# Spreading an attention stage's projections in pieces, stacking Q and K through DRAM, and weighing two key tiles in one visit

## The chip, the cores and the metric

One core of a Trainium2 chip runs the whole program. The metric is the device time of one execution in microseconds (us). The core has a matrix engine (PE, with its weight loads as PEld), a vector engine (DVE), a scalar engine (ACT), a general engine (POOL) and a queue that issues transfers (SP). Each has its own list of instructions, worked off in order; they wait for one another through semaphores.

## What is computed

```
x = x + tanh(g_xattn) * cross_attention(layernorm(x), ctx_768)   # 16 heads of 32, clip, softmax over 512 keys
x = x + tanh(g_ffn)   * moe(layernorm(x))                        # 8 experts, top 1, capacity 1.5 x tokens / 8, gelu
```

x is 8 x 512 x 512, ctx_768 is 8 x 512 x 384, all in FP32. Cross attention projects Q from x and K and V from ctx_768, takes softmax(clip(q k^T / sqrt(32))) v for each head and multiplies by Wo. The mixture sends each token to the expert with the largest logit; an expert has 512 x 2048 and 2048 x 512 weights, and 768 places.

## The kernel before

Four parts follow one another: `attention` (the stage that the change is mostly in), `projection` (Wo and the logits), `routing` (indices by expert), and `experts`. FP32 products are made in FP32R halves: a value is split in a high part (ACT reads the PSUM bank and writes it) and a low part (DVE reads the bank and subtracts the high one), and a product is the three terms low-high, high-low, high-high. Only the product with the probabilities is done in plain FP32.

**Steps.** `attention` is one software pipeline over 512 steps s and a tail of 30. A batch (8) has 4 groups g of 4 heads; a group has 16 tiles, one step each, so a batch has 64 steps. PE does in step s: the score tile of step s (L361, 128 queries x 512 keys, K=96, into one of two `score_bank`s), the turned score tile of step s-22 (L372, keys x queries, K=97: row 97 of the operands takes the shift off, into one of two `turn_bank`s), and then the rest. DVE takes the row maximum of each score tile (L525); PE may write a score bank again only when the maximum of two steps before is done (L360). ACT takes the exponent of each turned tile (L461) into `prob`, POOL clips four of them at once (L294). Sixteen maxima of a group make its shift: PE turns them (fill "m", one step after the group's last), DVE bounds them in three instructions (L499 to L504), and SP writes 8 KB to DRAM and reads it back into row 97 of the Q stack (`lay_shift`); the group's first turned tile, six steps later, waits for it.

**Visits.** Every fourth step `weigh` (L375) multiplies the four heads of one key tile: four strips of 32 columns of PE, side by side, make `att_bank` (L386) and then, with ones, `sum_bank` (L389), 8 instructions each. Before, a visit falls on the steps with s mod 4 = 2. When the four key tiles of a group are in, DVE normalises (L527 to L537, four instructions, in the step behind the visit), and SP stores the result. The pipeline keeps `QUADS` = 3 probability buffers.

**Fills.** What makes the next operands is called a fill: "x" and "c" (four transposes each, of the normalised x and of the context, 4 and 3 a batch), "q" and "k" (12 and 9 matmuls into one `proj_bank`, 4 each a batch), "v" (18 matmuls of 256 columns, 4 a batch). `PLAN` (L113) is a hand-written list: step within the batch, kind, number, batches ahead. All matmuls of a fill are issued behind that step's tile and visit. ACT makes the high part in the same step (`read`), DVE the low one (`low`, after the step's row maximum). For a fill q or k, SP then copies the high part twice and the low part once into the stack of its group (`stack`, three steps later): 3 parts x 4 heads = 12 transfers of 64 KB from SBUF to SBUF. There are three stacks of each kind, and the first score tile of a group waits for both of its own. The layer normalisation of the next batch is a list of DVE steps too (L574 to L581).

**Experts.** PE works for each expert through four chunks c: `up` (L1210) and, one chunk behind, `down` (L1227), over only the row tiles (`banks`) that are filled, which PE reads as a number and branches on (L1253 to L1259), so the code of an expert stands four times. The rows of the next expert are turned by 8 x 3 transposes (`turn`, L1181) between the banks of the last `down`; each pair waits for ACT and DVE to have split the pair before (L1190).

## Time and profile before

| | us |
|---|---|
| three timed runs | 2166.54, 2170.56 (median), 2172.81 |
| the profiled execution | 2169.52, span 2167.8 |
| PE busy | 1897.9 (88% of the span) |
| DVE busy | 1224.3 (56%) |
| ACT, POOL busy | 739.2 (34%), 478.8 (22%) |
| first score tile to last visit's end | 49.1 to 994.7 |
| experts | 1225 to 2168 |
| TensorE clock granted, mean | 0.933 |

The span is what the profile shows between its first and last instruction. The attention stage is 44% of it and the experts another 43%. PE's granted clock is a share of 2.4 GHz and is either 1 or 0.5 at a time; a mean below 1 tells how much of a stretch was at half.

### The profile page before, as it was taken

The page shows a single profiled execution, that of the slowest core. Times are in us where ns is not written, and L with a number is a line of the kernel's source. Part 1 is how long each engine was busy: PE and PEld are TensorE (multiplying, and loading weights), DVE is VectorE, ACT ScalarE, POOL GpSimd, SP SyncE. Part 2 cuts the span into 40 slices and gives each one's busy share as a digit, 9 for nine tenths or more (in the row PEclk, how much of TensorE's full clock was granted, in tenths as well). Part 3 has the DMA queues.
Part 4 walks back from the last instruction along what each step waited for, and adds up shares of the span by engine and source line. Part 5 has one row for each costly group of instructions (what it writes and reads, how often), then busy time and mean ns, then how long its engine had stood idle before and what let it go on. Part 6 is the DMA issues. An engine that isn't in the chain of part 4 may idle for free. (4 is left out here: it accounts for less than half of the span.)

```text
span 2167.8 us, 27583 instructions
## 1 busy us (share of the span) xinstructions
PE 1897.9 (88%) x10318; PEld 1363.1 (63%) x10318; DVE 1224.3 (56%) x2040; ACT 739.2 (34%) x1395; POOL 478.8 (22%) x295
## 2 busy tenths in 40 slices
PE   3889989898989898986897489998999899989797
PEld 2545444444555444533654388888988898878786
DVE  3565757575656565555895444645464546464522
ACT  2243434344444333332221133333333333333320
POOL 1122222222222222234342120303030302030101
PEclk8899999999999998987999599999999999999899
DMA  5232323232322322214331463323223322323210
GB/s 170 59 103 69 93 64 92 63 102 69 82 82 67 92 66 61 69 40 180 121 117 60 88 225 126 130 83 126 83 98 113 112 96 89 126 90 118 75 36 29
DMA packets 132991, 203.97 MB, mean 94 GB/s; under 512 B 40263, under 2 KB 44871, under 8 KB 132816
## 3 DMA queue, kind: packets, MB, share of 16 engines
q1 hardware_dynamic: 122960, 172.44, 26.4%
q0 software_dynamic: 9888, 29.48, 4.0%
q8 instruction: 107, 1.75, 0.4%
q14 instruction: 36, 0.29, 0.0%
HBM read 126.02 MB, written 38.08 MB: 76 GB/s over the span
## 5 line engine op out<-in xcount | busy, mean ns | idle before, releaser
L525 DVE TENSOR_REDUCE top<-score_bank 128x1 f32<-128x512 f32 x512 | 337.7, 683 | 202.8 <-PE score_bank L361 201.8
L294 POOL TENSOR_SCALAR prob<-prob 128x2048 f32<-128x2048 f32 x128 | 242.6, 1896 | 723.3 <-ACT prob L461 723.3
L461 ACT ACTIVATE prob<-turn_bank 128x512 f32<-128x512 f32 x512 | 290.9, 596 | 282.5 <-PE turn_bank L372 278.2
L361 PE MATMUL score_bank<-ks,qs 96*128 96x512 f32 x512 | 244.7, 480 | 101.8 <-DVE top L525 56.1
L1316 ACT ACTIVATE gel<-up_bank,b1s 128x384 f32<-128x384 f32 x256 | 149.1, 582 | 410.9 <-PE up_bank L1210 389.3
L361 PEld LDWEIGHTS score_bank<-ks,qs 96*128 96x128 f32 x512 | 101.6, 199 | 251.2 <-DVE top L525 141.8
L1408 DVE CAST hh<-gel 128x768 fp32r<-128x768 f32 x128 | 71.9, 562 | 297.3 <-ACT gel L1316 296.2
L1210 PE MATMUL up_bank<-gTh,w1l 128*128 128x256 f32 (+1 forms) x1024 | 187.1, 305 | 51.0 <-issue 38.7
L372 PE MATMUL turn_bank<-qs,ks 97*128 97x512 f32 x512 | 214.3, 421 | 4.9 <-ACT prob L461 2.5
L1210 PEld LDWEIGHTS up_bank<-gTh,w1l 128*128 128x128 f32 x1024 | 158.1, 194 | 56.5 <-issue 41.2
L1166 POOL DMA_INDIRECT out<-res,idx_s x48 | 48.2, 1005 | 626.7 <-DVE res L1394 618.1
L1210 PE MATMUL up_bank<-gTh,w1h 128*128 128x256 f32 (+1 forms) x1024 | 184.4, 303 | 1.5 <-issue 1.5
L1210 PE MATMUL up_bank<-gTl,w1h 128*128 128x256 f32 (+1 forms) x1024 | 185.1, 303 | 0.0
L1227 PE MATMUL ey_bank<-w2h,hl 128*128 128x512 f32 x576 | 159.6, 398 | 0.0
L1227 PE MATMUL ey_bank<-w2l,hh 128*128 128x512 f32 x576 | 157.7, 395 | 0.0
L1227 PE MATMUL ey_bank<-w2h,hh 128*128 128x512 f32 x576 | 157.6, 395 | 0.0
L1210 PEld LDWEIGHTS up_bank<-gTh,w1h 128*128 128x128 f32 x1024 | 156.5, 193 | 1.7 <-issue 1.7
L1210 PEld LDWEIGHTS up_bank<-gTl,w1h 128*128 128x128 f32 x1024 | 156.8, 193 | 0.0
L386 PE MATMUL att_bank<-prob,v 128*32 128x512 f32 x1024 | 153.5, 674 | 1.4 <-POOL prob L294 0.8
L389 PE MATMUL sum_bank<-prob,ones 128*32 128x512 f32 x1024 | 146.2, 645 | 0.0
L1160 POOL DMA_INDIRECT xg<-rows_dram,idx_g x48 | 101.0, 2104 | 197.2 <-DVE res L1387 150.5
L1227 PEld LDWEIGHTS ey_bank<-w2h,hh 128*128 128x128 f32 x576 | 108.0, 188 | 26.4
(197 smaller groups left out, 2642.9 us busy)
## 6 DMA issues: line engine op xcount, KB each, us to landing
w1s<-in_L_ffn_w SPq DMA_DIRECT2D x32, 1024.0 KB, 5.0
w2s<-in_L_ffn_w SPq DMA_DIRECT2D x32, 1024.0 KB, 5.2
qs<-qh SPq DMA_DIRECT2D x256, 64.0 KB, 2.0
ks<-kh SPq DMA_DIRECT2D x256, 64.0 KB, 2.0
xn<-in_x SPq DMA_DIRECT2D x8, 1024.0 KB, 6.1
qs<-ql SPq DMA_DIRECT2D x128, 64.0 KB, 2.0
ks<-kl SPq DMA_DIRECT2D x128, 64.0 KB, 2.0
attn_dram<-att SPq DMA_DIRECT2D x32, 256.0 KB, 2.3
```

The costliest lines, as they stand in the source:

```text
L294: pool.tensor_scalar(prob[n % QUADS][:], prob[n % QUADS][:], 1.0, EXP_FLOOR, ALU.min, ALU.max).then_inc(clipped, 1)
L361: pe.matmul(score_bank[s % 2][:], qs[g % SLOTS][0:R3, j, t * P:(t + 1) * P], ks[g % SLOTS][0:R3, j, :], start=True, stop=True).then_inc(sc ...
L372: pe.matmul(turn_bank[u % 2][:], ks[g % SLOTS][:, j, k * P:(k + 1) * P], qs[g % SLOTS][:, j, :], start=True, stop=True).then_inc(turn_full, 1)
L386: pe.matmul(att_bank[j * D:(j + 1) * D, :], v[:, k, h * D:(h + 1) * D], prob[n % QUADS][:, j, :], start=(k == 0), stop=(k == T - 1))
L389: last = pe.matmul(sum_bank[j * D:(j + 1) * D, :], ones[:, 0:D], prob[n % QUADS][:, j, :], start=(k == 0), stop=(k == T - 1))
L461: act.activation(prob[n % QUADS][:, j, :], turn_bank[u % 2][:], ACT.Exp).then_inc(exp_done, 1)
L525: dve.tensor_reduce(top[g % 2][:, n:n + 1], score_bank[s % 2][:], AX_X, ALU.max).then_inc(top_done, 1)
L1160: pool.indirect_dma_start(xg[:, k, :], None, rows_dram, bass.IndirectOffsetOnAxis(ap=idx_g[:, k:k + 1], axis=0), bounds_check=N, oob_is_er ...
L1210: last = pe.matmul(up_bank[n % 2][:, 0:width], w[:, k, f * P:(f + 1) * P], t[:, k, half * HALF:half * HALF + width], start=(i == 0 and k = ...
L1227: last = pe.matmul(y_bank[k][:], h[:, f, k * P:(k + 1) * P], w[:, f, :], start=(c == 0 and i == 0 and f == 0), stop=(c == CH - 1 and i == ...
L1316: act.activation(gel[f % 2][:, half * HALF:(half + 1) * HALF], up_bank[n % 2][:, 0:HALF], ACT.Gelu, bias=b1s[:, c * FT + f:c * FT + f + 1] ...
L1408: dve.tensor_copy(hh[s][:, f, :], gel[f % 2][:]).then_inc(hh_done, 1)
```

## The change

- `PLAN` now gives every fill of q, k and v several steps (q and k three pieces, v two), each piece a third of the matmuls (one term) or a half; q3 and k3 move ahead of v2 and v3; x and c stand on single steps 37 to 45. All pieces but the last leave the bank open.
- DVE makes a fill's low part one step later, behind the next row maximum; the layer normalisation's steps move from 22 to 35 to 9 to 32, POOL's from 28 to 16.
- `stack` is replaced: SP writes the high and the low part whole (256 KB each) into DRAM (`write_parts`, one step after the fill), and later (`read_at`: four steps after the fill, or when the stack is free, if that is later) reads the stack back by three transfers of 256 KB, 32 partitions x 4 heads x 2 KB each.
- `weigh` handles two key tiles in one visit, in the steps with s mod 8 = 2, ordered att, att, sum, sum; `QUADS` is 4.
- In `experts` the turns for the next expert stand in the `down` of chunk 2, no longer in that of chunk 3.

```diff
-    SLOTS, QUADS = 3, 3
-    STACK = 3 * HG * 16
+    SLOTS, QUADS = 3, 4
+    STACK = 3 * 16
...
-    PLAN = [(2, "q", 1, 0), (4, "k", 1, 0), (8, "v", 1, 0), (18, "q", 2, 0), (20, "k", 2, 0), (26, "v", 2, 0), (29, "v", 3, 0)]
-    PLAN += [(34, "q", 3, 0), (36, "k", 3, 0)] + [(38 + c, "x", c, 1) for c in range(CT)] + [(42 + c, "c", c, 1) for c in range(CKT)]
-    PLAN += [(50, "q", 0, 1), (52, "k", 0, 1), (60, "v", 0, 1)]
+    PLAN = [((0, 1, 3), "q", 1, 0), ((4, 5, 7), "k", 1, 0), ((11, 13), "v", 1, 0)]
+    PLAN += [((16, 17, 19), "q", 2, 0), ((20, 21, 23), "k", 2, 0), ((24, 25, 27), "q", 3, 0), ((28, 29, 31), "k", 3, 0)]
+    PLAN += [((32, 33), "v", 2, 0), ((35, 36), "v", 3, 0)]
+    PLAN += [((s,), "x", c, 1) for c, s in enumerate((37, 39, 40, 41))] + [((s,), "c", c, 1) for c, s in enumerate((43, 44, 45))]
+    PLAN += [((47, 48, 49), "q", 0, 1), ((51, 52, 53), "k", 0, 1), ((60, 61), "v", 0, 1)]
...
+            write_at.setdefault(s + 1 if s >= 0 else s, []).append(i)
+            read_at.setdefault(max(s + 4, (g - SLOTS + 1) * GT + TURN) if s >= 0 else s, []).append(i)
...
+            def write_parts(i):
+                kind = FILLS[i][1]
+                high, low, written = (qh, ql, q_written) if kind == "q" else (kh, kl, k_written)
+                sp.wait_ge(fill_high, highs(i))
+                sp.dma_start(parts_dram[kind][0], f32(high[:])).then_inc(written, 16)
+                sp.wait_ge(fill_low, lows(i))
+                sp.dma_start(parts_dram[kind][1], f32(low[:])).then_inc(written, 16)
...
-                for part in ((0, 1) if kind == "q" else (0, 2)):
-                    for j in range(HG):
-                        sp.dma_start(f32(stacked[slot][part * D:(part + 1) * D, j, :]), f32(high[j * D:(j + 1) * D, :])).then_inc(done[slot], 16)
...
+                sp.wait_ge(written, 32 * (g + 1))
+                for k, part in enumerate((0, 0, 1) if kind == "q" else (0, 1, 0)):
+                    sp.dma_start(f32(stacked[slot][k * D:(k + 1) * D, :, :]),
+                                 parts_dram[kind][part].rearrange("(j p) s -> p j s", p=D)).then_inc(done[slot], 16)
...
-                pe.wait_ge(clipped, n + 1)
+                pe.wait_ge(clipped, n + 2)
...
+                for k in (k0, k0 + 1):
+                    for j in range(HG):
+                        h = g % CT * HG + j
+                        pe.matmul(att_bank[j * D:(j + 1) * D, :], v[:, k, h * D:(h + 1) * D], prob[(g * T + k) % QUADS][:, j, :],
+                                  start=(k == 0), stop=(k == T - 1))
+                for k in (k0, k0 + 1):
+                    for j in range(HG):
+                        last = pe.matmul(sum_bank[j * D:(j + 1) * D, :], ones[:, 0:D], prob[(g * T + k) % QUADS][:, j, :],
+                                         start=(k == 0), stop=(k == T - 1))
+                last.then_inc(weighed, 2)
...
-                if 0 <= u < TILES and u % HG == HG - 1:
-                    weigh(u // HG)
-                for i in at_step.get(s, []):
-                    fill(i)
+                if 0 <= u < TILES and u % (2 * HG) == 2 * HG - 1:
+                    weigh(u // HG - 1)
+                for i, part, parts in parts_at.get(s, []):
+                    fill(i, part, parts)
...
-                for i in at_step.get(s, []):
+                for i in at_step.get(s if s < 0 else s - 1, []) if s else []:
...
-                down(e, 2, banks)
-                down(e, 3, banks, more)
+                down(e, 2, banks, more)
+                down(e, 3, banks)
```

## Rows read from the trace of the kernel before

**Rows 1.** Windows, five batches: length, busy PE, PEld, DVE, ACT, POOL; clock, DMA share, GB/s.
```profile
126.07:706.67 580.60, 526.47 (x2860) 285.51 (x2860) 369.96 (x625) 237.24 (x470) 157.56 (x90) 0.94 0.30 80
```

**Rows 2.** Timeline of SP, the loads of xn: start, length in us; first and last of six.
```profile
126.07 0.59 SPq L269 DMA_DIRECT2D xn<-in_x  x1
...
706.67 0.59 SPq L269 DMA_DIRECT2D xn<-in_x  x1
```

**Rows 3.** Timeline of PE, one visit of the strips between two steps.
```profile
403.20 0.40 PE L361 MATMUL score_bank<-ks,qs 96*128 96x512 f32 x1
...
403.76 1.06 PE L386 MATMUL att_bank<-prob,v 128*32 128x512 f32 x8
404.65 1.04 PE L389 MATMUL sum_bank<-prob,ones 128*32 128x512 f32 x8
405.62 0.50 PE L361 MATMUL score_bank<-ks,qs 96*128 96x512 f32 x1
405.96 0.40 PE L372 MATMUL turn_bank<-qs,ks 97*128 97x512 f32 x1
```

**Rows 4.** Timeline of PE, pieces of projections: four matmuls of Q, three of V.
```profile
407.02 0.52 PE L347 MATMUL proj_bank<-wvl,cTh 128*128 128x256 f32 x3
407.37 0.52 PE L347 MATMUL proj_bank<-wvh,cTh 128*128 128x256 f32 x3
...
425.54 1.10 PE L334 MATMUL proj_bank<-xTl,wqh 128*128 128x512 f32 x4
426.47 1.10 PE L334 MATMUL proj_bank<-xTh,wqh 128*128 128x512 f32 x4
```

**Rows 5.** Groups by line and shape; busy us, mean ns | idle before: transposes of x; the shift.
```profile
L504 DVE TENSOR_SCALAR shift<-over 16x128 fp32r<-16x128 f32 x32 | 45.5, 1422 | 1.1
...
L325 PE MATMUL proj_bank<-ident,xn 128*128 128x128 f32 x128 | 21.5, 297 | 20.6 <-DVE xn L489 17.3 <-DVE xTl L508 3.1
```

**Rows 6.** Timeline, a normalisation on DVE, and the PE row that waits for what follows it.
```profile
412.23 0.69 DVE L525 TENSOR_REDUCE top<-score_bank 128x1 f32<-128x512 f32 x1 [1.70 <-PE score_bank L361]
412.83 0.71 DVE L529 STREAM_TRANSPOSE sumT<-sum_bank 128x512 f32<-128x512 f32 x1
...
415.22 1.28 DVE L525 TENSOR_REDUCE top<-score_bank 128x1 f32<-128x512 f32 x2
415.95 0.79 PE L361 MATMUL score_bank<-ks,qs 96*128 96x512 f32 x1 [2.25 <-DVE top L525]
```

**Rows 7.** Timeline, a score and the row maximum that reads it.
```profile
434.70 0.50 PE L361 MATMUL score_bank<-ks,qs 96*128 96x512 f32 x1 [0.18 <-DVE top L525]
435.16 0.68 DVE L525 TENSOR_REDUCE top<-score_bank 128x1 f32<-128x512 f32 x1
```

**Rows 8.** Timeline, the checksum of NaN on DVE, once in a batch.
```profile
460.31 1.77 DVE L571 TENSOR_TENSOR nan_acc<-qsum,ksum 128x4 f32<-128x4 f32 x1
```

**Rows 9.** Timeline, last copies of a K stack on SP, and the next first score.
```profile
503.77 2.49 SPq L244 DMA_DIRECT2D ks<-kl  x4
507.81 0.59 PE L361 MATMUL score_bank<-ks,qs 96*128 96x512 f32 x1 [2.50 <-issue]
```

**Rows 10.** DMA issues: count, KB of one, median us from issue to landing.
```profile
ks<-kl SPq DMA_DIRECT2D x128, 64.0 KB, 2.0
...
attn_dram<-att SPq DMA_DIRECT2D x32, 256.0 KB, 2.3
```

**Rows 11.** Instructions of single lines (ns min/median/max), and PE rows: starts of experts.
```profile
L1253 PEldq COMPARE_BRANCH  x1: 4867/4867/4867, 1468.2 to 1468.2; - x1
1473.34 1.62 PE L1210 MATMUL up_bank<-gTh,w1l 128*128 128x384 f32 x4 [6.46 <-issue]
...
L1259 PEldq COMPARE_BRANCH  x1: 3369/3369/3369, 1587.1 to 1587.1; - x1
1590.95 0.71 PE L1210 MATMUL up_bank<-gTh,w1l 128*128 128x256 f32 x4 [0.20 <-issue]
2019.20 1.62 PE L1210 MATMUL up_bank<-gTh,w1l 128*128 128x384 f32 x4 [13.54 <-issue]
```

More of the change, by code:

```diff
@@ L274, in _ @@
                         lay_shift(n)
-                for i in at_step.get(s if s < 3 else s - 3, []) if s < 0 or s > 2 else []:
-                    if FILLS[i][1] in "qk":
-                        stack(i)
+                for i in write_at.get(s, []):
+                    write_parts(i)
+                for i in read_at.get(s, []):
+                    stack(i)
                 u = s - TURN - WEIGH - NORM - 1
@@ L301, in _ @@
             for s in range(LAST):
-                if s % BT == 28 and s // BT + 1 < B:
+                if s % BT == 16 and s // BT + 1 < B:
                     deviation(s // BT + 1)
@@ L309, in _, with fill @@
         def _(pe):
-            def fill(i):
+            def fill(i, part, parts):
                 _, kind, n, b = FILLS[i]
                 bank = proj_bank[i % 2]
-                if i >= 2:
+                if part == 0 and i >= 2:
                     if FILLS[i - 2][1] == "v":
@@ L327, in fill @@
                     wh, wl, th, tl, tiles = (wqh, wql, xTh, xTl, CT) if kind == "q" else (wkh, wkl, cTh, cTl, CKT)
-                    if n == 0:
+                    if n == 0 and part == 0:
                         pe.wait_ge(fill_low, lows(place["x", CT - 1, b] if kind == "q" else place["c", CKT - 1, b]))
@@ L331, in fill @@
                         pe.wait_ge(w_low, 2 if kind == "q" else 3)
-                    for k, (w, t) in enumerate(((wl, th), (wh, tl), (wh, th))):
+                    for k in range(part * 3 // parts, (part + 1) * 3 // parts):
+                        w, t = ((wl, th), (wh, tl), (wh, th))[k]
                         for c in range(tiles):
@@ L338, in fill @@
                     cols = slice(half * C // 2, (half + 1) * C // 2)
-                    if n == 0:
+                    if n == 0 and part == 0:
                         pe.wait_ge(fill_low, lows(place["c", CKT - 1, b]))
@@ L342, in fill @@
                         pe.wait_ge(w_low, 4)
-                    for j in range(2):
+                    for j in range(part * 2 // parts, (part + 1) * 2 // parts):
                         keys = slice((t0 + j) * P, (t0 + j + 1) * P)
@@ L351, in fill @@
                     last = pe.transpose(bank[0:GT, 0:P], top[n % 2][:], ident[:])
-                last.then_inc(fill_full, 1)
+                if part == parts - 1:
+                    last.then_inc(fill_full, 1)
             def score(s):
@@ L383, in weigh @@
                         pe.wait_ge(att_done, g)
-                for j in range(HG):
-                    h = g % CT * HG + j
-                    pe.matmul(att_bank[j * D:(j + 1) * D, :], v[:, k, h * D:(h + 1) * D], prob[n % QUADS][:, j, :],
-                              start=(k == 0), stop=(k == T - 1))
-                for j in range(HG):
-                    last = pe.matmul(sum_bank[j * D:(j + 1) * D, :], ones[:, 0:D], prob[n % QUADS][:, j, :],
-                                     start=(k == 0), stop=(k == T - 1))
-                last.then_inc(weighed, 1)
+                for k in (k0, k0 + 1):
[8 more added lines that the diff above has]
+                last.then_inc(weighed, 2)
             pe.wait_ge(keep["made"], MADE)
@@ L455, in _ @@
                     n, j = u // HG, u % HG
-                    if j == 0 and n < QUADS:
+                    if j == 0 and n < 3:
                         act.wait_ge(w_low, 2 + n)
@@ L1233, in down @@
                         last.then_inc(down_done, 1)
-                    if more and c == CH - 1:
+                    if more and c == CH - 2:
                         i = banks.index(k)
```

45 lines of the change are left out of this document (25 added, 20 removed).

## The prediction, made before the changed kernel was run

> **What bounds the kernel now.** Read first the busy shares by slice: PE is nearly full in the attention stage and in the experts, and nothing of the change touches what lies between. Then the windows view [rows 1]: over five batches of the attention stage PE is busy 0.91, DVE 0.64, the clock is 0.94. No engine is full, so the timeline must show where PE stands still. SP's loads of xn come once a batch, so a batch of 64 steps takes (706.67 - 126.07) / 5 = 116.1 us [rows 2]. PE's own work in it is less. A step without extras is two matmuls, 0.47 us: 403.20 is followed by the turned tile, and the strips would have begun at 403.67. The visit of the strips holds the next score back from 403.67 to 405.62, and that score is 0.10 longer than usual to the next instruction (0.34 for 0.235): 2.05 us [rows 3]. Four matmuls of Q take 0.93, three of V 0.35 [rows 4], so a Q fill is 2.80, K (9 matmuls) 2.10, V 2.10. Transposes of x keep PE busy 21.5 / 32 = 0.67 a fill, of which I take 0.47 as time on the path, the rest is the pipelined end [rows 5]. A batch: 64 x 0.47 + 16 x 2.05 + 4 x (2.80 + 2.10 + 2.10) + 7 x 0.47 + 4 x 0.15 = 94.8 us. The other 21 us are waits and half clock.
>
> The waits have three kinds. (1) PE may be at most two score tiles ahead of DVE. After the normalisation on DVE the next row maxima are late, and PE, which has nothing but two short steps then, waits 2.25 us [rows 6]; that comes in three of four groups, and the half clock follows it (the 0.79 score in the same row). While a whole Q fill or a visit runs, DVE in its turn has no tile and idles. (2) Between fills the steps go at DVE's pace, about 0.6 instead of 0.47. (3) At the start of a group PE waits for the K stack: its last copies are issued until 506.26, and the first score runs at 507.81 after 2.50 us of waiting [rows 9]; SP issues 24 copies of about 0.62 for a Q and K stack, 15 us.
>
> **Strips, two key tiles in one visit.** Rows 3 split a visit: 0.09 before it, 0.88 for the first eight instructions, 0.97 to the next score, 0.10 in it. Doubled, I take 0.09 + 3 x 0.88 + 0.97 + 0.10 = 3.80 against 4.10, so 0.30 saved, 2.4 us a batch. Bounds: nothing saved, if accumulating in the same bank costs at each of the two inner borders what the outer edges cost; at most 0.31, if only edges count. What it costs: DVE idles longer in one piece (3.7 us, of which it can fill two row maxima), and after it eight steps come without a visit, so more of them run at DVE's pace. With no projections between, that would lose: a pair takes 8.5 us for eight steps, two single visits 8.3. It pays only with the pieces between.
>
> **The pieces.** I follow PE and DVE through each span of eight steps, from the score behind a visit to the score behind the next. PE: 0.47 a step, 0.10 in the first, the pieces (Q 0.93, K 0.70, V 1.06, x or c 0.47), 3.70 for the visit. DVE: a row maximum starts 0.46 after its score and takes 0.68 [rows 7], in a row 0.6 to 0.64; the other operations on 512 columns the same 0.6; normalisation 415.22 - 412.83 = 2.39 [rows 6]; the shift's three instructions 1.42 + 0.6 [rows 5]; the NaN checksum 1.7 once [rows 8]. Score s waits for row maximum s-2.
>
> Steps 3 to 10: PE 7.56 + 3.03, DVE shorter, 10.8. Steps 11 to 18: V, two of Q, the normalisation and layer statistics on DVE. Score 14 waits for row maximum 12, at 1.14 + 2.39 + 0.6 + 0.6 = 4.7, PE would have come at 3.6; after that DVE's pace until 16; 13.8. Steps 19 to 26: pure PE, 7.56 + 4.9 = 12.5. Steps 27 to 34: three of K, one of Q, two of V, with the normalisation beside them (wait 0.4), 14.8. Steps 35 to 42: 11.6. Steps 43 to 50: the worst; low parts of c come behind the normalisation, the bank of c2 is free only at 4.8, wait 2.3; 14.3. Steps 51 to 58: 10.8. Steps 59 to 66: 12.6. Sum 101.2 us. PE's own work is 92.4 of it. To this I add 1.6 for the clock: 0.94 in rows 1 is 12% of the time at half, 14 us a batch, which costs at most 7; it follows the long waits, and as these shrink I let a quarter stay. So 102.8 against 116.1: 13.3 a batch.
>
> **Stacks through DRAM.** SP issues 5 transfers instead of 12 a stack. The path of the tightest one, k1: piece at step 7 ends at 5.5 us (from score 3), high part 6.5, low part behind row maximum 8 at 7.3, written and landed 0.6 + 2.3 later [rows 10] at 10.2, three reads issued to 12.0, landed at 14.5. A landing of 256 KB from DRAM into 32 partitions is in no row: nearest below, 64 KB between SBUF's partitions, 2.0; above, 256 KB to DRAM, 2.3 [rows 10]; I take 2.5 and up to 6 for the range. Score 16 is due at 10.8 + 6.6 = 17.4, so 2.9 us are spare; k2, q3 and k3, and the next k0 have 3.6 or more. The 2.5 us wait of rows 9 goes, which the 101.2 contain; late next is DVE. Behind SP's waits stand the shift of a group and the store of its result. In the steps 17, 33, 49 and 1 nothing is queued ahead of the shift but work whose semaphores are up; the low part one step later costs the shift 0.7 to 2.0 us of the visit's time, and it still lands 1 us or more before its turned tile. Cover gone, a late shift stalls a group by what it is late.
>
> The Trainium skill, "DMA: Bandwidth & Descriptors" (where the 2 us go), says that completion dominates a transfer and can take surprisingly long when HBM is the target; that speaks against two passages through DRAM. The 2.3 us for 256 KB in rows 10 show no such delay here.
>
> Four buffers: a quad may be overwritten four steps after its visit, as before, so nothing. ACT and POOL have the same work; the visit's last clip is due five steps after its exponent, as before.
>
> **Whole stage.** Head, first score to the xn load at 126.07, 77 us now [rows 2]: no visits until step 34, there DVE and PE have 20 us each for 18 steps, and two waits for K remain: I get 57, so 20 saved. Six periods 6 x 13.3 = 80. From there to the last score 10 (the last batch makes no operands for a next one; those steps go at DVE's pace). The tail loses 2, as both last key tiles wait for the last clip. 108 us.
>
> **Experts.** Where the next expert runs other code than the one before, the sequencer of PE fetches it at the branches: 3.37 out of the old, 4.87 into the new, and PE stands 6.46 us at 1473.34; three such starts (6.3 to 6.5) and one of 13.54 [rows 11]. The branch is reached only when the last turns' wait for DVE is over, 8.24 + 0.2 - 6.46 = 2.0 us ahead of PE's end. With the turns in chunk 2, no wait stands in the last `down`, and the sequencer runs ahead as far as its queue allows. At 1587.1 it was ahead by the 18 matmuls that ran to 1590.75 [rows 11]; 17 or 18 `down` matmuls are 4.1 us. Saved 4.1 - 2.0 = 2.1 at three starts, 3.6 and a wait of 0.9 for turns at the fourth: 11 us. Bounds: 0 (the branch waits for PE to drain) and 28 (all of 8.4 us is covered four times). DVE and ACT are done with chunk 3 some 4 us after its `up`, in the second bank of the `down` that gets the turns, so these don't wait.
>
> The Trainium skill, "TensorE: Matmul & The Clock Gate" (its table), gives PE's queue a depth of 64. That would be 32 pairs of load and matmul, 7.5 us, an estimate from that page, and the waits at the three starts would nearly vanish: 14 us less than my forecast. The trace shows no lead above 18 pairs.
>
> **Sum.** The profiled execution took 2169.5 (span 2167.8), 1 below the median of the timed runs. 2169.5 - 108 - 11 = 2050.5; I give 5 back for short waits that a path doesn't see, and forecast 2056 for the median.
>
> **The rivals.**
> - Banks, not pieces, decide: the extra operations of DVE fall between row maxima in nearly every step of the spans that are at DVE's pace, and the long visit starves it. For: two score banks are a short lead, and 64% of DVE's time now is made during PE's short steps. Against: in four of eight spans PE's sum is the larger by 1.5 us or more. A batch would be 109 instead of 103: 2056 + 8 x 6 = 2104. Chance 0.16.
> - PE's sequencer runs further ahead in a plain `down` than any row shows, and 8.4 us of each start are covered: 4 x 4.3 = 17 more, 2039. Chance 0.06.
> - Slower: the way through DRAM is late. Place: the first score of each of 31 groups, which waits for K. Price: what it lands behind the due time. Up to 3 us more than my 7.2 from low part to stack nothing happens; to lose all of the 114 us it must be 3.7 us a group later still, thus 14 us for the way. At 15 us it would be 2056 + 31 x 4.9 = 2208. For: one transfer in flight behind another on a busy queue, xn's 1 MB among them. Against: DMA is busy 0.30 [rows 1]. Chance 0.06.
> - The change does nothing net: savings of PE's time end in the same waits. 2169, chance 0.02. It would need a PE that stands still 10 us more a batch than my path has, with no row to carry it.
>
> Forecast 0.70, its own range 2030 to 2085. Range 2028 to 2112. A difference of 0.3% (6.5 us) is about what can be told from none here. Faster 0.92, same 0.02, slower 0.06.
>
> **What would show it.** The loads of xn 101 to 105 us apart; in the visit 16 instructions in 1.75 to 1.8 us for each of the two products; no wait above 1.5 us at score 14, one near 2 at step 45; first scores of groups that wait for nothing but DVE; DVE above 0.70 busy in five batches, PE about 0.93 to 0.95; the starts of experts at 4 us and 10 instead of 6.4 and 13.5. It is wrong if PE's rows are released by a DMA of qs or ks, if score rows wait for row maxima all through a span, or if the clock of the stage falls below 0.94.

## The result, and the profile after

| | before | after |
|---|---|---|
| median of the timed runs, us | 2171.68 (4 runs) | 2093.11 (4 runs, 2083.68 to 2101.42) |
| ratio, 95% interval | | 0.9639, 0.9588 to 0.9689 |
| profiled execution, span | 2169.52, 2167.8 | 2088.45, 2086.7 |
| first score tile starts | 49.05 | 46.33 |
| score 0 to score 64 | 108.8 | 98.5 |
| six batches, score 64 to 448 | 698.6 (116.4 each) | 645.0 (107.5 each) |
| score 448 to 511 | 107.3 | 98.3 |
| last score to last instruction of the last visit | 30.3 | 35.6 |
| from there to the first `down` of the experts | 288.9 | 289.2 |
| first to last `down` | 871.8 | 860.7 |

The change is faster by 3.6%. 2056 was forecast, so 37 us of the gain did not come; the time lies inside the range (2028 to 2112) and above the likeliest case's own range (2030 to 2085). The parts in the table are differences of start times in the two traces. They add up to the 81.1 us between the two profiled executions: 2.72 before the first score, 10.3, 53.6, 9.0, a tail longer by 5.3, 0.3 lost between, 11.1 in the experts.

First the windows of the kernel after over four batches, in the columns of [rows 1], and the first and the last of its six loads of xn, which answer to [rows 2].

```profile
110.03:540.23 430.20, 397.05 (x2289) 242.39 (x2289) 276.70 (x501) 193.33 (x376) 126.05 (x73) 0.96 0.46 126
```
```profile
110.03 0.40 SPq L288 DMA_DIRECT2D xn<-in_x  x1
...
647.16 0.40 SPq L288 DMA_DIRECT2D xn<-in_x  x1
```

A batch now takes (647.16 - 110.03) / 5 = 107.4 us; 101 to 105 was forecast. PE is busy 397.05 / 430.20 = 0.92 (0.93 to 0.95 forecast), DVE 0.64 (above 0.70 forecast), and the clock rose from 0.94 to 0.96. DMA went from a share of 0.30 to 0.46: the operands pass twice. The batch and the shares of PE and DVE thus miss their forecasts, all in the same direction: PE still stands still or runs at half clock more than the path by hand had it.

The visit of two key tiles on PE, which answers to [rows 3]:

```profile
509.20 0.40 PE L383 MATMUL score_bank<-ks,qs 96*128 96x512 f32 x1
...
509.76 1.92 PE L409 MATMUL att_bank<-prob,v 128*32 128x512 f32 x16
511.50 1.90 PE L413 MATMUL sum_bank<-prob,ones 128*32 128x512 f32 x16
513.33 0.50 PE L383 MATMUL score_bank<-ks,qs 96*128 96x512 f32 x1
```

The next score would have begun at 509.20 + 0.47 = 509.67; it begins at 513.33, and is 0.10 longer: 3.76 us, where 3.80 was forecast and two single visits cost 4.10: 0.34 saved, against 0.30. The sixteen instructions take 1.74 (511.50 - 509.76) and 1.83. That step of the sum was sized right.

What the visit does to DVE is seen right behind it. PE's rows, the scores of steps 30 and 31 of the same batch, and then DVE's of the same time and POOL's clip; this is the case of [rows 6].

```profile
517.60 0.50 PE L383 MATMUL score_bank<-ks,qs 96*128 96x512 f32 x1 [0.27 <-DVE top L549]
...
520.51 0.80 PE L383 MATMUL score_bank<-ks,qs 96*128 96x512 f32 x1 [2.18 <-DVE top L549]
...
521.52 1.49 PE L355 MATMUL proj_bank<-cTh,wkh 128*128 128x512 f32 x3
```
```profile
513.87 0.69 DVE L549 TENSOR_REDUCE top<-score_bank 128x1 f32<-128x512 f32 x1 [3.54 <-PE score_bank L383]
514.48 0.71 DVE L553 STREAM_TRANSPOSE sumT<-sum_bank 128x512 f32<-128x512 f32 x1
...
516.86 0.68 DVE L549 TENSOR_REDUCE top<-score_bank 128x1 f32<-128x512 f32 x1
517.46 0.74 DVE L537 SCALAR_TENSOR_TENSOR ql<-proj_bank,bqT,qh 128x512 fp32r<-128x512 f32 x1
518.12 1.14 DVE L72 TENSOR_TENSOR tmp<-r 128x4 f32<-128x4 f32 x1
...
519.69 0.16 DVE L78 TENSOR_TENSOR rs<-r,tmp 128x4 f32<-128x4 f32 x1
519.77 0.68 DVE L549 TENSOR_REDUCE top<-score_bank 128x1 f32<-128x512 f32 x1
```
```profile
517.35 1.89 POOL L314 TENSOR_SCALAR prob<-prob 128x2048 f32<-128x2048 f32 x1 [6.31 <-ACT prob L485]
```

DVE (first row) stood idle for 3.54 us during the visit. Then the normalisation (514.48 to 516.86), one row maximum, a low part, and the layer-norm's four small operations on 128 x 4 keep it busy until the next row maximum at 519.77. PE runs out of banks and waits 2.18 us, and behind the wait comes half clock: the granted clock is 1.00 over the visit (509 to 513) and 0.50 from 520.51 to 523.00, the tile takes 0.80 for 0.50, the three K matmuls 1.49 for 0.86. The prediction's path had a wait of 0.4 in this span.

PE's waits in the attention stage, by line and releaser: us in total, times, the longest. Before:

```profile
PE score_bank L361 <- DVE top L525: 56.1, 53, 2.9
PE score_bank L361 <- issue: 23.9, 12, 3.5
PE score_bank L361 <- DMA ks<-kl: 17.1, 2, 13.4
```

The waits without a named cause ("issue") stand at the first scores of groups; they are gone in the last experiment below, whose only change is the way through DRAM, so they count as waits for the stacks. And after:

```profile
PE score_bank L383 <- DVE top L549: 39.8, 48, 2.4
PE score_bank L383 <- DMA ks<-parts_k: 18.9, 6, 9.0
PE proj_bank L345 <- DVE cTl L534: 16.2, 7, 2.3
...
PE att_bank L409 <- POOL prob L314: 2.7, 1, 2.7
```

The waits for K at first scores fell from 41.0 (23.9 + 17.1) to 18.9 us. Without the very first score, which waits 13.4 before and 9.0 after, it is 27.6 and 9.9. Behind these 9.9 are five first scores that are still released by a transfer of `ks`, which the prediction had named as a sign of being wrong. The waits for row maxima fell much less, and 16 us of waits for the low part of c at step 45 are new: seven of 2.3 each, forecast as one of 2.3 a batch.

The stacks, in the page's columns (count, KB of one, us from issue to landing), answer to [rows 10]; below them SP's timeline around one K stack (start, length of the issue).

```profile
qs<-parts_q SPq DMA_DIRECT2D x96, 256.0 KB, 4.1
ks<-parts_k SPq DMA_DIRECT2D x96, 256.0 KB, 4.9
...
parts_q<-ql SPq DMA_DIRECT2D x32, 256.0 KB, 2.1
...
parts_k<-kl SPq DMA_DIRECT2D x32, 256.0 KB, 4.5
```
```profile
371.79 1.28 SPq L262 DMA_DIRECT2D qs<-parts_q  x3
...
373.62 0.40 SPq L251 DMA_DIRECT2D parts_k<-kl  x1
379.52 1.27 SPq L262 DMA_DIRECT2D ks<-parts_k  x3
```

A landing out of DRAM takes 4.1 to 4.9 us (medians), not the 2.5 that I took (6 was the bound), and the write of K's low part, issued right behind Q's three reads, takes 4.5 where Q's takes 2.1. Here the low part is issued at 373.62 and lands at 379.45, 5.8 us later, and only then are the reads issued. Their last lands at 384.84, and score 16 starts at 384.93. In this group the way from the end of the low part (373.59) to the stack is 11.3 us; in the eight groups that stand at this place it is 10.2 to 11.9, where the prediction took 7.2.

The starts of experts, which answer to [rows 11]: the first of the two branches (ns min/median/max, start) and PE's rows.

```profile
L1278 PEldq COMPARE_BRANCH  x1: 3467/3467/3467, 1392.4 to 1392.4; - x1
```
```profile
1395.61 1.10 PE L1251 MATMUL ey_bank<-w2h,hh 128*128 128x512 f32 x4
1400.94 1.30 PE L1234 MATMUL up_bank<-gTh,w1l 128*128 128x384 f32 x3 [4.24 <-issue]
...
1937.42 1.62 PE L1234 MATMUL up_bank<-gTh,w1l 128*128 128x384 f32 x4 [9.22 <-issue]
```

The first branch is reached at 1392.4, and PE works until 1395.61 + 1.10 = 1396.71: 4.3 us ahead, where 4.1 was forecast; it is 4.3 at the three other starts too, each time with 17 matmuls still to start. The second branch, into the new code, takes 4.75 from 1395.9, to 1400.7. The four starts take 4.24, 4.67, 4.89 and 9.22 us.

### The profile page after: what moved, and what is told of

It reads as the page before. It is cut to its first block and busy times, and to the rows that moved or that the text cites. A ratio compares the mean times of both kernels' runs of the same rounds, so it can differ in the third digit from the quotient of the medians.

```text
span 2086.7 us, 27134 instructions
## 1 busy us (share of the span) xinstructions
PE 1851.4 (89%) x10318; PEld 1389.2 (67%) x10318; DVE 1190.2 (57%) x2040; ACT 745.3 (36%) x1395; POOL 478.0 (23%) x295
## 3 DMA queue, kind: packets, MB, share of 16 engines
q1 hardware_dynamic: 132176, 205.97, 32.8%
q8 instruction: 106, 1.74, 0.4%
## 5 line engine op out<-in xcount | busy, mean ns | idle before, releaser
L549 DVE TENSOR_REDUCE top<-score_bank 128x1 f32<-128x512 f32 x512 | 344.5, 686 | 308.0 <-PE score_bank L383 306.7
L485 ACT ACTIVATE prob<-turn_bank 128x512 f32<-128x512 f32 x512 | 299.1, 599 | 410.0 <-PE turn_bank L394 406.8
L383 PE MATMUL score_bank<-ks,qs 96*128 96x512 f32 x512 | 235.4, 461 | 60.3 <-DVE top L549 39.8
L1184 POOL DMA_INDIRECT xg<-rows_dram,idx_g x48 | 101.0, 2104 | 220.1 <-DVE res L1411 173.5
L409 PE MATMUL att_bank<-prob,v 128*32 128x512 f32 x1024 | 128.1, 619 | 2.7 <-POOL prob L314 2.7
L1251 PEld LDWEIGHTS ey_bank<-w2l,hh 128*128 128x128 f32 x576 | 108.0, 188 | 26.4
```

The lines of the kernel that those rows point to most:

```text
L383: pe.matmul(score_bank[s % 2][:], qs[g % SLOTS][0:R3, j, t * P:(t + 1) * P], ks[g % SLOTS][0:R3, j, :], start=True, stop=True).then_inc(sc ...
L409: pe.matmul(att_bank[j * D:(j + 1) * D, :], v[:, k, h * D:(h + 1) * D], prob[(g * T + k) % QUADS][:, j, :], start=(k == 0), stop=(k == T - 1))
L485: act.activation(prob[n % QUADS][:, j, :], turn_bank[u % 2][:], ACT.Exp).then_inc(exp_done, 1)
L549: dve.tensor_reduce(top[g % 2][:, n:n + 1], score_bank[s % 2][:], AX_X, ALU.max).then_inc(top_done, 1)
L1184: pool.indirect_dma_start(xg[:, k, :], None, rows_dram, bass.IndirectOffsetOnAxis(ap=idx_g[:, k:k + 1], axis=0), bounds_check=N, oob_is_er ...
L1251: last = pe.matmul(y_bank[k][:], h[:, f, k * P:(k + 1) * P], w[:, f, :], start=(c == 0 and i == 0 and f == 0), stop=(c == CH - 1 and i == ...
```

## The experiments

All times are medians in us; each kernel was timed beside the kernel before (2169.5 to 2172.7 in the four groups of runs), and a ratio is to that. "Whole change" is the kernel after, 2093.1; the interval of its ratio is 11 us to either side, so differences of 18 or 20 from it are known only roughly.

**Turns.** One part undone: the turns back in the last chunk.

```diff
-                    if more and c == CH - 2:
+                    if more and c == CH - 1:
...
-                down(e, 2, banks, more)
-                down(e, 3, banks)
+                down(e, 2, banks)
+                down(e, 3, banks, more)
```

> The changed kernel (2093 us) with one part undone: the turns for the next expert stand in the down of the last chunk again. Theory: the branch fetches are covered less, so the starts of experts wait 6.4 us three times and 13.5 once instead of 4.2 to 4.9 and 9.2: 11 us more, 2104. Rival: the time comes back elsewhere (DVE, which finishes an expert earlier in the changed kernel, is what sets the next start): less than 4 us more, 2093 to 2097.

Measured 2105.67, ratio 0.968 (0.9641 to 0.9718). The turns' move is worth 12.6 us. The starts are again about those of before: 6.51, 6.87, 6.95 and 13.4.

**Pieces undone, pairs kept.** `PLAN` with the steps of before, one step a fill.

```diff
-    PLAN = [((0, 1, 3), "q", 1, 0), ((4, 5, 7), "k", 1, 0), ((11, 13), "v", 1, 0)]
...
+    PLAN = [((2,), "q", 1, 0), ((4,), "k", 1, 0), ((8,), "v", 1, 0), ((18,), "q", 2, 0), ((20,), "k", 2, 0), ((26,), "v", 2, 0), ((29,), "v", 3, 0)]
...
```

> The changed kernel with each projection in one piece again, on the old steps; pair visits, four buffers, stacks through DRAM, low parts one step later stay. Theory: pairing alone brings only 2.4 us a batch and loses most of it to steps at DVE's pace, and the waits behind the normalisation (2.2 us, three a batch) return: a batch near 113 instead of 107.5, 2093 + 7.5 x 5.3 = 2133. Rival: the gain is in the strips and the stacks, not the pieces: 2093 to 2100.

Measured 2182.61, ratio 1.0043 (1.0027 to 1.0059): without the pieces nothing of the change is left, and 2133 was expected. Its waits for row maxima nearly doubled against the whole change, and of each batch 22.2 us are at half clock, against 8.5:

```profile
PE score_bank L381 <- DVE top L547: 77.1, 87, 2.8
```

**Pairs undone, pieces kept.** `weigh` with one key tile every fourth step; four buffers stay.

```diff
-                pe.wait_ge(clipped, n + 2)
+                pe.wait_ge(clipped, n + 1)
...
-                for k in (k0, k0 + 1):
+                for k in (k0,):
...
-                last.then_inc(weighed, 2)
+                last.then_inc(weighed, 1)
...
-                if 0 <= u < TILES and u % (2 * HG) == 2 * HG - 1:
-                    weigh(u // HG - 1)
+                if 0 <= u < TILES and u % HG == HG - 1:
+                    weigh(u // HG)
```

> The changed kernel with one key tile a visit, every four steps, as before; the pieces and all else stay. Theory: 64 more visits' edges of 0.30 us are paid, 19 us, and some 6 come back because DVE idles in shorter pieces: 2106. Rival (the double visit starves DVE, and is what kept the batch at 107.5 instead of the forecast 102.8): faster than 2093, about 2075.

Measured 2051.02, ratio 0.9443 (0.9405 to 0.948): the pair visit loses 42 us. Even the rival had only 2075. The same place as above, PE in this kernel (the scores of steps 29 to 31 of batch 4, and the visit of step 30):

```profile
496.37 0.40 PE L383 MATMUL score_bank<-ks,qs 96*128 96x512 f32 x1
...
497.95 0.50 PE L383 MATMUL score_bank<-ks,qs 96*128 96x512 f32 x1 [0.26 <-DVE top L549]
...
498.61 1.06 PE L409 MATMUL att_bank<-prob,v 128*32 128x512 f32 x8
499.49 1.04 PE L413 MATMUL sum_bank<-prob,ones 128*32 128x512 f32 x8
500.87 0.50 PE L383 MATMUL score_bank<-ks,qs 96*128 96x512 f32 x1 [0.34 <-DVE top L549]
...
501.45 0.86 PE L355 MATMUL proj_bank<-cTh,wkh 128*128 128x512 f32 x3
```

DVE is as late here as in the whole change (its row maximum of step 29, for which score 31 waits, runs at 500.13, after the same operations). But PE has the visit of step 30 to do meanwhile, waits 0.34 instead of 2.18, and the clock stays full: the K matmuls take 0.86. The medians of the eight-step spans over batches 1 to 6 show where the pair gains and where it loses. The forecast's row is the path, without the 1.6 us a batch that the prediction adds for the clock:

| steps | 3-10 | 11-18 | 19-26 | 27-34 | 35-42 | 43-50 | 51-58 | 59-66 | sum |
|---|---|---|---|---|---|---|---|---|---|
| forecast | 10.8 | 13.8 | 12.5 | 14.8 | 11.6 | 14.3 | 10.8 | 12.6 | 101.2 |
| whole change (pairs) | 11.0 | 15.0 | 12.4 | 17.3 | 12.3 | 15.8 | 10.9 | 12.8 | 107.5 |
| single visits | 11.4 | 13.3 | 12.8 | 14.0 | 12.2 | 16.2 | 10.4 | 12.7 | 103.0 |
| pairs, shortest of the six | 11.0 | 13.9 | 12.4 | 15.8 | 12.3 | 14.3 | 10.9 | 12.8 | 103.3 |
| single, shortest of the six | 11.4 | 13.3 | 12.8 | 14.0 | 12.2 | 14.6 | 10.4 | 12.7 | 101.4 |

The sums are of unrounded values. The spans of the last two rows ran at a granted clock of 1.00. At full clock the pair thus costs 1.9 us a batch, 1.7 of it in steps 27 to 34. The rest of the 4.5 between the medians is half clock, and in steps 11 to 18 waits for K at score 16 (0.25 to 1.44 us in three of the six batches, none above 0.25 with single visits).

**Stacks by copies within SBUF, in the new plan.** The twelve copies of before, but issued at the steps at which the changed kernel reads from DRAM, four steps behind the fill (before: three); the rest of the change kept.

```diff
-                sp.wait_ge(written, 32 * (g + 1))
-                for k, part in enumerate((0, 0, 1) if kind == "q" else (0, 1, 0)):
-                    sp.dma_start(f32(stacked[slot][k * D:(k + 1) * D, :, :]),
-                                 parts_dram[kind][part].rearrange("(j p) s -> p j s", p=D)).then_inc(done[slot], 16)
+                sp.wait_ge(fill_high, highs(i))
+                for part in ((0, 1) if kind == "q" else (0, 2)):
+                    for j in range(HG):
+                        sp.dma_start(f32(stacked[slot][part * D:(part + 1) * D, j, :]), f32(high[j * D:(j + 1) * D, :])).then_inc(done[slot], 16)
...
```

> The changed kernel with the stacks copied within SBUF again (12 copies of 64 KB each, issued at the steps at which the changed kernel reads from DRAM), no parts in DRAM. Theory: SP needs 7.5 us to issue a stack; K would come 2.9 us late at step 16, 1 at 32, 3 at 48, 2.8 at 64: some 8 us a batch more, about 2150. Rival (the way through DRAM, with landings of 4 to 5 us, is what made the changed kernel slower than forecast): 2085 or less.

Measured 2173.44, ratio 1.0004 (0.9987 to 1.0022). This is beyond the 2150 expected. With the pieces the product is complete later, and SP's twelve copies, issued as here, come too late (copies issued a step or more earlier were not run); PE's waits in the stage:

```profile
PE score_bank L385 <- DMA ks<-kl: 69.3, 17, 13.4
PE score_bank L385 <- DVE top L551: 41.0, 49, 2.8
```

**The layer-norm's small operations earlier.** In the whole change, out of the span behind step 26 (`layernorm_deviation` at step 20, `layernorm` from 21).

```diff
-                    if q == 28:
+                    if q == 20:
...
-                    if q in range(29, 29 + T):
-                        layernorm(b, q - 29)
+                    if q in range(21, 21 + T):
+                        layernorm(b, q - 21)
```

> The changed kernel with the layer normalisation's last part (four short instructions and four of 512 columns on DVE) moved from steps 28 to 32, beside a group's normalisation, to steps 20 to 24, where PE is the bound. Theory (with pair visits no visit covers DVE's lag behind the normalisation, so score 31 waits 2.0 to 2.2 us and the clock halves behind it): the span of steps 27 to 34 goes from 17.3 to about 15, 2093 - 7 x 2.3 = 2077. Rival (the pair visit loses by its own 3.7 us in which DVE idles, wherever DVE's other work stands): no change, 2088 to 2098.

Measured 2075.29, ratio 0.9555 (0.9516 to 0.9593): 18 us gained by the medians. By the traces the span of steps 27 to 34 falls from 17.3 to 14.1, but that of steps 19 to 26, which gets the operations, rises from 12.4 to 13.9, and that of 11 to 18 from 15.0 to 16.4.

**The normalisation in three steps.** In the whole change, the transpose of the sums, the reciprocal with its transpose, and the product each behind a row maximum of its own; `attn_dram` is stored two steps later.

```diff
-            def normalise(g):
-                dve.wait_ge(weighed, (g + 1) * T)
-                dve.transpose(sumT[:], sum_bank[:]).then_inc(norm, 1)
...
+            def normalise(g, k):
+                if k == 0:
+                    dve.wait_ge(weighed, (g + 1) * T)
+                    dve.transpose(sumT[:], sum_bank[:]).then_inc(norm, 1)
+                elif k == 1:
...
+                for k in range(3):
+                    if 0 <= u - k < TILES and (u - k) % GT == GT - 1:
+                        normalise((u - k) // GT, k)
```

> The changed kernel with the four instructions of a group's normalisation spread over three steps (11, 12, 13 of 16), one row maximum before each, instead of in one piece of 2.4 us. Theory (cover behind the normalisation): waits at scores 14, 31, 46 and 62 shrink, some 3 us a batch, 2093 - 7.5 x 3 = 2070. Rival (DVE's sum of work decides, not its order): 2088 to 2098.

Measured 2073.14, ratio 0.9543 (0.9504 to 0.9582): 20 us gained. The spans 43 to 50 and 11 to 18 fall (15.8 to 13.9, 15.0 to 14.3); steps 27 to 34 stay as long as they were (17.6), and L72 takes 1.84 us there instead of 1.14 (last section).

**Both, with pair visits.** The two edits above together: `layernorm` moved, and `normalise` in three steps.

> Both of these moves, pair visits. Theory: most of the waits for row maxima go, a batch of 107.5 comes to 102 or 103, about 2055. Rival (DVE's pauses in pair visits): 2085 to 2095.

Measured 2059.24, ratio 0.9484 (0.9444 to 0.9524). The span of steps 27 to 34 is down from 17.3 to 13.5, below the 14.0 of single visits without these edits.

**Both, with single visits.**

> Both of these moves, with one key tile a visit. Theory: the single visit at step 14 had covered the lag already, so little is left to gain over single visits alone (2051): 2040; and with the lag gone the pair visit is as good or better by its edges, so this run should not be more than 10 us faster than both moves with pairs. Rival: single visits stay 40 us faster than pairs whatever DVE's order: 2045 against 2085 or more with pairs.

Measured 2039.41, ratio 0.9387 (0.9352 to 0.9421): single visits are still 20 us ahead, where at most 10 was expected. By the traces 7 of it lie in the six batches, 6.5 in the tail, 3.5 in the first and the last batch, 3 in the experts, which are the same code. With pairs, score 16 waits for K in seven of the eight batches (0.65 to 4.85 us), with single visits in batch 0 alone (5.05); in the middle batches the spans of steps 11 to 18 are 15.3 against 13.6 us. On the whole a batch is only 1.2 shorter (101.8 to 103.0), because single visits now meet a wait of their own: the first visit of a group follows four steps behind the last of the one before (eight with pairs), and the product of the normalisation, now late by choice, still reads the bank. The first row is of the kernel with pairs, the second of that with single visits.

```profile
PE score_bank L383 <- DVE top L549: 24.8, 48, 0.9
```
```profile
PE att_bank L409 <- DVE att L564: 21.8, 29, 1.6
...
PE score_bank L383 <- DVE top L549: 3.5, 7, 0.8
```

**Neither pieces nor pairs.** The plan of before and single visits; the rest of the change kept (stacks through DRAM, low parts a step later, layer-norm's steps, turns, four probability buffers).

> The changed kernel with projections in one piece and one key tile a visit: what is left of the change is stacks through DRAM, the turns' place, the low parts one step later. With the runs so far it closes a square: pieces and pairs 2093, pieces and single 2051, lumps and pairs 2183. Theory (a pair visit costs by the cover it takes from DVE's lag, in either case, and lumps double the places): lumps and single 2172 - 11 (experts) - 8 x 2.5 (K late) = 2140 or a little more. Rival (lumps themselves cost 90 us): 2141 too if the two add up exactly, but 2110 if the pairs only hurt where pieces are missing.

Measured 2097.53, ratio 0.9663 (0.9636 to 0.9689). I had expected 2140: the rest of the change brings 72 us (2169.5 beside it) without either of the two parts that I had thought were the main ones. With it the square is complete:

| us | one fill a step | pieces |
|---|---|---|
| single visits | 2097.5 | 2051.0 |
| pair visits | 2182.6 | 2093.1 |

The pair costs 42 us with pieces and 85 without; the pieces bring 46 with single visits and 90 with pairs.

**The best version.** Single visits, the small operations early, the normalisation in two steps instead of three, and c's last two transposes one step later. The lines are against the kernel of the run "both, with single visits".

```diff
-... [((s,), "c", c, 1) for c, s in enumerate((43, 44, 45))]
+... [((s,), "c", c, 1) for c, s in enumerate((43, 45, 46))]
...
-                elif k == 1:
+                else:
...
-                elif k == 2:
...
-                for k in range(3):
+                for k in range(2):
```

> Single visits, pieces, the layer normalisation's last part at steps 20 to 24, a group's normalisation in two pieces instead of three (so that the visit at step 14 need not wait for the result: 21.8 us of waits in the run with three), and the transposes of c at steps 43, 45 and 46 (the third is behind a visit, 9.8 us of waits for its bank). Theory: 2039 - 15 - 8 = 2016 to 2025. Rival: what these waits give back is taken by row maxima that come later: 2036 to 2042.

Measured 2019.24, ratio 0.932 (0.9294 to 0.9346). It beats the kernel before by 6.8% and the whole change by 74 us. A batch takes 97.9 us; PE's own work with single visits is 94.8. Windows of 420 us inside batches 1 to 4, and two of PE's waits in the stage:

```profile
110.00:530.00 420.00, 411.94 (x2460) 243.89 (x2459) 297.36 (x537) 207.89 (x407) 135.52 (x77) 1.00 0.50 141
```
```profile
PE att_bank L409 <- DVE att L563: 9.8, 16, 0.7
PE score_bank L383 <- DVE top L549: 4.2, 12, 0.8
```

PE is busy 0.98 there, the clock is 1.00 and DVE, at 0.71, is where the prediction had put it. The two edits were not run apart; by the spans, the steps behind the normalisations of 11 to 18 and 27 to 34 got shorter by 1.1 us each, and 43 to 50, with c's transposes, by 1.5.

**The best version, Q read one step later.**

```diff
-            read_at.setdefault(max(s + 4, ...
+            read_at.setdefault(max(s + (5 if kind == "q" else 4), ...
```

> The run before with the Q stack read one step later, so that K's parts are written to DRAM ahead of Q's three reads in the one queue. Theory: K's write landed 5.9 us after its issue because 768 KB of Q's reads lay ahead of it; the 14 us of waits for K at first scores shrink by 4 to 8 us: 4 to 8 below the run before. Rival: what counts is the sum of the bytes, not their order: the same within 3 us.

Measured 2022.04, ratio 0.9318 (0.9288 to 0.9349), not told apart from the version above. K's transfers in this kernel (count, KB, us to landing; the version above has 4.9 and 2.5):

```profile
ks<-parts_k SPq DMA_DIRECT2D x96, 256.0 KB, 6.1
parts_k<-kl SPq DMA_DIRECT2D x32, 256.0 KB, 2.0
```

K's write lands after 2.0 us, as on a quiet queue, so it had indeed stood behind Q's reads. But K's own reads, now beside Q's, land after 6.1 for 4.9. The rival was right: moving Q's reads behind K's writes only moves the time.

**The stacks through DRAM alone.** The kernel before with `write_parts`, the new `stack` and its reads four steps behind the fill, and nothing else of the change.

> The kernel before with one part of the change alone: the Q and K stacks go through DRAM (five transfers a stack on SP, read four steps after the product is complete). The lumps of the projections, single visits, three probability buffers, the steps of the low parts and of the layer-norm and the turns in the last chunk are those of before. Lumps with single visits and the whole rest of the change took 2097.5, 72 below before. Theory: of these 72 the turns make 11, the other steps some 5, and the stacks the rest, since they take 14 of 24 issues from SP and end the wait for K at the first score of a group. Then this kernel takes 2112 to 2122. Rival: the wait for K was mostly hidden, and what made the rest is DVE's order (low parts a step later, layer-norm 13 steps earlier, out of reach of POOL's clip and of the normalisation). Then it takes 2145 or more. In either case the wait behind the K stack's transfers at first scores should fall from 17.1 us plus 23.9 without a named cause to under 20 in all.

Measured 2133.42, ratio 0.9814 (0.9796 to 0.9831): 38 us, between theory (50 to 60) and rival (27 or less). The stage is 36.1 us shorter by its trace, and its wait for K explains most of it: of 41.0 us 9.6 are left, and without the very first score, which lies ahead of the stage, of 27.6 us 0.3.

```profile
PE score_bank L381 <- DVE top L547: 57.8, 57, 2.9
PE score_bank L381 <- DMA ks<-parts_k: 9.6, 2, 9.2
```

The other 36 us between this kernel and 2097.5 are 15.9 in the experts (the turns) and 17.1 in the stage, where waits for row maxima fall from 57.8 to 34.8. What differs there is DVE's order (the low parts a step later, the layer-norm earlier), POOL's step of the layer-norm and the fourth buffer; they were not run apart, and that the order is the cause is inferred from those waits.

## Why the prediction was right, and where not

**What bounds the kernel** was read rightly: PE's path plus waits for DVE and for K. The best version shows it from the other side: take the waits away, and a batch falls to 97.9 with no work of PE removed.

**The pair visit.** The step "0.30 saved, 2.4 us a batch" failed. Not in its size at the place where I had it (3.76 measured, 3.80 forecast; in spans where PE decides, 3 to 10 and 19 to 26, the pair is 0.34 to 0.35 shorter than two single visits). It failed because the visit was priced as PE's time alone. A visit at step 30 stood where PE had nothing to do but wait for DVE after a normalisation, and cost little there. The pair moved it into step 26, where DVE idles for 3.5 us, and left the wait bare: 2.45 us of waits in steps 27 to 34 instead of 0.60. That span is 3.2 us longer than with single visits, 1.7 at full clock and the rest half clock. At step 14 the cover was small: score 14 waits 1.06 us with either kind of visit, and the pair adds 0.45 at score 15. The median of steps 11 to 18 is 1.7 longer, of which 0.6 is left where the clock is full and K in time. The single-visit kernel shows this directly, and the kernel with both edits on DVE shows it from its cause: with the lag gone, the span of steps 27 to 34 with pairs is 13.5. By the traces 26.5 of the 42 us lie in the six batches, 5.5 in the tail, 5 in the first and last batch, and 5 ahead of the stage and in the experts, whose code is the same. I forecast 2 for the tail, and the step is right as far as it goes: the wait for the last clip is 2.7 instead of 0.8. The other 3.6 come with a lower clock (0.81 for 0.93); two kernels with single visits have a tail as long, 34.2 and 33.7 us, at 0.79 and 0.80, without that wait.

**The path by hand.** 101.2 was forecast for the eight spans, 107.5 came, and 102.8 with the 1.6 for the clock. 2.5 of the 6.3 are in steps 27 to 34, 1.2 in 11 to 18, 1.5 in 43 to 50, all three behind a normalisation; the five others are within 0.7. At full clock the spans add up to 103.3: the path itself was 2.1 short, 1.0 of it in steps 27 to 34. The other 4.2 are half clock and late K stacks, for which 1.6 was put down. The rival "banks, not pieces" had 109 a batch and 2104, from DVE starved by the long visit. With 107.5 and 2093 the kernel stands between forecast and rival, and nearer to the rival: its mechanism was there, though in two or three spans of eight rather than all through them. It had a chance of 0.16.

**The clock.** "I let a quarter stay" failed as well. By the granted clock of the six batches, 13.7 us a batch are at half before, 8.5 after, 3.4 with single visits, 1.7 with single visits and both edits on DVE. Much of the half clock followed the long waits, as said; since these stayed, more than half of it did. It does not follow each of them: in steps 27 to 34 the same 2.45 us of waits stand in all six batches, and two of the six ran at full clock throughout. What decides between them no run here shows.

**DVE's small operations.** The prediction gave the layer-norm's four operations on 128 x 4 no line of their own; they are part of why its path had a wait of 0.4 at steps 27 to 34. They took 519.77 - 518.12 = 1.65 us, since the first ends with POOL's clip (below). Moving them brought 18 us by the medians, 11 between the two profiled executions. The shift and the checksum came out cheaper than the path had them, for the same reason.

**Stacks through DRAM** were right as a whole and the size of the landing was wrong. The way from low part to stack was taken as 7.2 us, with 2.9 spare at score 16; it took 10.2 to 11.9 there (the low part itself ends where the path had it, 7.3 us behind score 3), and nothing was spare: in six of the eight batches score 16 starts 0.09 us after the stack's landing, in the two others 0.34. The tightest place was named rightly: the late ones are all score 16, 5.4 us in batch 0 and 0.25 to 2.32 in four others. With a wait above 0.5 us the steps 11 to 18 of batches 1, 5 and 7 take 15.9 to 16.9 us, where batches 4 and 6 take 13.9 (batch 3, with no such wait but partly at half clock, takes 17.1). The rival "late everywhere, 2208" did not come. Alone the stacks bring 38 us, and the SBUF copies in the new plan, issued as they were, cost 80. The statement that completion can take surprisingly long when HBM is the target (the Trainium skill, "DMA: Bandwidth & Descriptors", where the 2 us go) was weighed against the plan. The transfers that have DRAM as their target don't show it here (2.1 us for Q's parts, 2.0 for K's when nothing stands ahead); what was longer than taken are the reads out of DRAM (4.1 to 4.9) and the queueing behind them.

**Head, periods, rest.** 20 was forecast for the head up to the first load of xn, 13.3 came (110.03 - 46.33 = 63.7 us against 77.0); score 16 waited 5.4 there. Six periods 80, came 6 x (116.1 - 107.4) = 52.2. From there to the last score 10, came 7.4. The tail 2 lost, came 5.3. The prediction missed that the first score starts 2.72 earlier. The 5 us kept back were far too few: the time fell in the range, but 28 us of the 37 that did not come are the six periods.

**Experts.** 11 was forecast, 11.1 came by the two traces and 12.6 by undoing the part. The starts are 9.7 us shorter in sum (32.8 to 23.0). The lead is 4.3 us at all four starts, so the rival of a deeper queue is out, and with it the lead of 7.5 us.

## What to carry to other kernels

Price a moved piece of work twice, by its own engine's time and by the wait that it was covering: a visit that costs little where the engine would have waited is lost when it is merged into a neighbour that is already full. Where two engines take turns through two banks, first shorten the longest unbroken run of the slower one (here by splitting the normalisation and moving small operations away), then fill the faster one's idle steps. When several parts are changed together, undo each: here one lost 42 us, and one that seemed only to make room won 38 alone.

## What the runs showed of the hardware

- **Three small operations of DVE on SBUF tiles, begun beside POOL's clip, end with it.** L72 above starts at 518.12 and ends at 519.26; the clip started at 517.35 and ends at 519.24. Means of groups (busy us, mean ns) of the kernel after, then L72 in the kernel with the small operations early, then in that with the normalisation in three steps (ns min/median/max):

```profile
L528 DVE TENSOR_SCALAR shift<-over 16x128 fp32r<-16x128 f32 x32 | 9.0, 280 | 1.1
...
L595 DVE TENSOR_TENSOR nan_acc<-qsum,ksum 128x4 f32<-128x4 f32 x8 | 1.2, 151 | 0.0
```
```profile
L72 DVE TENSOR_TENSOR tmp<-r x7: 141/150/154, 75.3 to 710.2; 128x4 f32<-128x4 f32 x7
```
```profile
L72 DVE TENSOR_TENSOR tmp<-r x7: 152/1844/1844, 85.2 to 717.7; 128x4 f32<-128x4 f32 x7
```

  The shift took 1422 ns in [rows 5] and takes 280 after, and the checksum of [rows 8] 1.77 us and then 0.15, only because their places against the clip changed: 36 and 13 us of DVE's busy time that the prediction had taken as fixed. In the kernel before, each checksum ends 0.01 to 0.02 us after the clip, and the shifts that begin beside it 0.07 to 0.08. Row maxima, which read PSUM, have a mean of 682 to 688 ns in every kernel. The Trainium skill, "SBUF — State Buffer" (Who interferes with whom), has the rule: a DVE instruction with two SBUF inputs, or in a two-port mode, and a GpSimd instruction that reads SBUF take a shared port pair in turn, and the later one waits for the whole of the other. The trace agrees: whatever their own length, the later ones end within 0.08 us of the clip's end.
- **A landing of 256 KB from DRAM in 32 partitions** took 4.1 us for Q and 4.9 for K (medians, three in a row), and a write of 256 KB 2.0 to 2.1 on a quiet queue and 4.5 to 6.4 behind 768 KB of reads.
- **A visit's price is at its borders.** 0.88 for each eight instructions, single or double, and 0.34 saved where two visits became one. The Trainium skill, "TensorEngine Tiling (Array Packing)" (Key Properties), says that a change of tiling mode drains the engine; the rows show a price at the borders, and can't show that it is a drain. The accumulation of two key tiles in one bank cost nothing beside.
